# A four-layer graph network: pipelined node stages, and mean-layer sums read straight from the gather ring

### What does this kernel compute?

```python
x = x + L0(h, edge_index, edge_attr)       # GINE, three rounds of messages and an MLP
# L1, mean over incoming edges
agg = segment_sum(h[src], dst);  deg = segment_sum(1, dst)
x = x + (agg / max(deg, 1)) @ W_l + b_l + h @ W_r
# L2, attention by 4 heads, summed over src
H = h @ W;  s = exp(leaky(H_s[src] + H_t[dst]) - max)
x = x + elu(segment_sum(s / denom * H[dst], src) + h @ residual_projection)
# L3, GATv2 over dst with self loops, output normed over the whole matrix
x = x + L3(h, edge_index)                  # needs x_l = h @ W_l, x_r = h @ W_r
```

### What was edited?

In `edges_mean` ACT's copy, its register loads and its wait for `ready` are gone. PE loads slot and group into registers itself, waits for `ready`, and reads the group's rows from the ring slot; the slot is freed by `seg`, the end of the matmuls.

`node_mean` and `node_gat` are written out for all 14 rounds. In `node_mean` a slot of the program does five different rounds at once: transpose of `acc` for round s+1, product with `W_l` for s, transpose of the normed rows for s-3, result products for s-4. The degree's reciprocal is taken for all nodes at once and applied to the product. Rows are normed by `bn_stats` and by ACT's scaled `Relu`; SP loads x; the residual goes out through DVE, the clearing of `acc` moves from DVE to POOL. In `node_gat` two rounds form a pair with one `Sqrt`; the own logits become matmuls with one column; x is saved without elu's -1, which `node_out` takes off its bias once; the loads of `load_d` go to POOL's queue within `node_gat`, and that stage is dropped.

The diff, cut to its core (headings stand for the function and engine):

```diff
 def edges_mean(nc, k, t):
...
-                    await_(sp, s, s["copied"], ends[f % 16])
+                    await_(sp, s, s["seg"], ends[f % 16])
                     sp.sem_inc(s["free"], 1)
...
-            act.wait_ge(s["one"], 1)
             counts = 0
             for st in range(GSTEPS):
-                if st % 8 == 0:
-                    slots, groups = steps_of(act, regs, k, st)
-
-                await_(act, s, s["ready"], groups[st % 8])
-                if st >= 4:
-                    act.wait_ge(s["seg"], st - 3)
-                nc.scalar.copy(msg[:, st % 4, :, 0:P + 1],
-                               rows[:, ds(slots[st % 8], 1), :, 0:P + 1].rearrange("p a u f -> p (a u) f")
-                               ).then_inc(s["copied"], 1)
...
+            regs = some_registers(pe, "ctl_mean", 16)
+            pe.wait_ge(s["one"], 1)
             for st in range(GSTEPS):
-                group_sums(nc, pe, s, seg, hot, msg, st, P + 1, "copied")
+                if st % 8 == 0:
+                    slots, groups = steps_of(pe, regs, k, st)
+                pe.wait_ge(s["hot"], st + 1)
+                await_(pe, s, s["ready"], groups[st % 8])
+                if st >= 4:
+                    pe.wait_ge(s["accd"], st - 3)
+                for u in range(G):
+                    ins = nc.tensor.matmul(seg[:, st % 4, 0:P + 1], hot[:, st % 4, u, :],
+                                           rows[:, ds(slots[st % 8], 1), u, 0:P + 1].rearrange("p a f -> p (a f)"),
+                                           start=u == 0, stop=u == G - 1)
...
@@ node_mean, DVE @@
+            def join(i):
+                dve.wait_ge(s["prod"], MEAN_SUM[i])
+                nc.vector.tensor_tensor(part[:, :, :], blocks(prod_all), along(rdeg[:, i * NB:(i + 1) * NB], P), ALU.mult
+                                        ).then_inc(s["scaled"], 1)
+                dve.wait_ge(s["scaled"], i + 1)
+                dve.wait_ge(s[f"x_in{i % 3}"], 16 * (i // 3 + 1))
+                if i >= 4:
+                    dve.wait_ge(s[f"x_out{i % 4}"], 16 * (i // 4))
+                nc.vector.tensor_tensor(x1[:, i % 4], x[:, i % 3], part[:, :, :], ALU.add).then_inc(s["summed"], 1)
+                dve.wait_ge(s["summed"], i + 1)
+                ln_measure(nc, s, dve, i, x1[:, i % 4], st, mv, sd)
+
+            def keep_res(i):
+                dve.wait_ge(s["prod"], MEAN_RES[i])
+                if i >= 2:
+                    dve.wait_ge(s[f"out{i % 2}"], 32 * (i // 2))
+                nc.vector.tensor_copy(res[:, i % 2], blocks(prod_all)).then_inc(s["resd"], 1)
...
+            for slot in MEAN_SLOTS:
+                if real(slot):
+                    join(slot)
...
+                if real(slot - 1):
+                    ln_scale(nc, s, dve, slot - 1, mv, sd)
+                if real(slot - 4):
+                    keep_res(slot - 4)
+                if real(slot - 5):
+                    i = slot - 5
+                    dve.wait_ge(s["tab_in"], 2 * i + 2)
+                    nc.vector.tensor_copy(hx[:, i * NB:(i + 1) * NB, :], tabw[:, i % 2, :, P:wide]).then_inc(s["hx"], 1)
...
@@ node_mean, GpSimd @@
+        def _(pool):
+            pool.wait_ge(s["turned"], MEAN_TURN_A[NR - 1])
+            pool.wait_ge(s["wa"], 3)
+            nc.gpsimd.memset(k.acc[:, :], 0.0).then_inc(s["cleared"], 1)
...
@@ node_mean, ScalarE @@
+            for slot in MEAN_SLOTS:
+                if real(slot - 1):
+                    ln_root(nc, s, act, slot - 1, sd)
+                if real(slot + 1):
+                    i = slot + 1
+                    copy(MEAN_TURN_A[i], aT[:, i % 2, :], MEAN_SUM[i - 2] if i >= 2 else 0)
...
+                    if i >= 2:
...
+                    ln_relu(nc, s, act, i, x1[:, i % 4], sd, h[:, i % 2])
+                if real(slot - 3):
+                    i = slot - 3
+                    copy(MEAN_TURN_H[i], hT[:, i % 2, :], MEAN_RES[i - 2] if i >= 2 else 0)
...
@@ node_mean, TensorE @@
+                    pe.wait_ge(s["copied"], MEAN_TURN_A[i])
+                    if i >= 1:
+                        pe.wait_ge(s["scaled"], i)
+                    if i >= 5:
+                        pe.wait_ge(s["resd"], i - 4)
+                    for b in range(NB):
...
+                if real(slot - 3):
+                    i = slot - 3
+                    pe.wait_ge(s["hn"], NB * (i + 1))
+                    pe.wait_ge(s["copied"], MEAN_TURN_H[i] - 1)
...
+                if real(slot - 4):
+                    i = slot - 4
+                    pe.wait_ge(s["copied"], MEAN_TURN_H[i])
+                    pe.wait_ge(s["cols"], 1)
+                    if i >= 1:
+                        pe.wait_ge(s["tab_in"], 2 * i)
+                        pe.wait_ge(s["resd"], i)
+                    pe.wait_ge(s["scaled"], min(i + 5, NR))
+                    for b in range(NB):
...
@@ node_gat, GpSimd @@
+            idx, loc, row, ends = k.tables_dram
+            pool.dma_start(k.idx[:, :], idx).then_inc(s["tables"], 16)
...
@@ node_gat, ScalarE @@
+            def results(i):
+                act.wait_ge(s["sides"], i + 1)
+                if i >= 2:
+                    act.wait_ge(s[f"out{i % 2}"], 16 * (i // 2))
+                nc.scalar.copy(tab[:, i % 2], blocks(pv)).then_inc(s["tabbed"], 1)
+                nc.scalar.copy(k.xr[:, i * (NB * P):(i + 1) * (NB * P)], rv).then_inc(s["righted"], 1)
+                act.wait_ge(s["zmm"], i + 1)
+                if i >= 1:
+                    act.wait_ge(s["own"], i)
+                nc.scalar.activation(leaky[:, :], zv, ACT.Relu, scale=0.8).then_inc(s["leaky"], 1)
+
+            act.wait_ge(s["low"], 1)
...
+            for p in range(PAIRS + 2):
+                if 1 <= p <= PAIRS:
+                    act.wait_ge(s["var"], p)
+                    nc.scalar.activation(sd[:, (p - 1) % 2, 1, :], sd[:, (p - 1) % 2, 0, :], ACT.Sqrt).then_inc(s["std"], 1)
+                if p >= 2:
+                    results(2 * p - 3)
+                if p < PAIRS:
+                    exp(2 * p)
+                    exp(2 * p + 1)
+                if 1 <= p <= PAIRS:
+                    relu(2 * p - 2)
+                    copy(2 * p - 2)
+                    relu(2 * p - 1)
+                    copy(2 * p - 1)
+                    results(2 * p - 2)
...
@@ node_gat, TensorE @@
+            for p in range(PAIRS):
+                if p >= 1:
+                    own_logits(2 * p - 1)
+                turn(2 * p)
+                turn(2 * p + 1)
+                sides(2 * p)
+                sums(2 * p)
+                sides(2 * p + 1)
+                own_logits(2 * p)
+                sums(2 * p + 1)
+            own_logits(NR - 1)
...
@@ node_out, layers @@
+            once(nc.vector.tensor_scalar(lnb[:, :], lnb[:, :], -1.0, None, ALU.add))
...
     node_gat(nc, k, t)
-    move_tables(nc, k, "load_d", False)
```

More of the change, by code:

```diff
@@ L1241, in edges_mean @@
 def edges_mean(nc, k, t):
-    with phase(nc, "mean", "ready free one lined hot copied seg accd lists bit keyed histo signs sorted lent turned taken "
+    with phase(nc, "mean", "ready free one lined hot seg accd lists bit keyed histo signs sorted lent turned taken "
                "listed counts sums", soft=slot_counts()) as (block, s, sb, ps):
         rows = sb("rows", [P, RING, G, W])
-        hot, msg = sb("hot", [P, 4, G, P]), sb("msg", [P, 4, G, W])
+        hot = sb("hot", [P, 4, G, P])
         seg, line = ps("seg", [P, 4, 512]), ps("line", [P, 512])
@@ L1419, in _ @@
             dve.wait_ge(s["counts"], 2)
-def node_mean(nc, k, t):
[L1425 to L1432, removed]
-        wl, wrp = sb("wl", [P, P]), sb("wrp", [P, P])
[L1434 to L1438, removed]
+MEAN_SLOTS = range(-1, NR + 5)
@@ L1518, in _ @@
-            once(nc.vector.tensor_scalar(ht[:, BLOCKS - 1, :], ht[:, BLOCKS - 1, :], padmask[:, 0:1], None, ALU.add))
+            def join(i):
[9 more added lines that the diff above has]
+                ln_measure(nc, s, dve, i, x1[:, i % 4], st, mv, sd)
@@ new lines, in relu, with copy @@
+            def relu(i):
+                if i >= 1:
+                    act.wait_ge(s["turned"], i)
+                act.wait_ge(s["nrm"], i // 2 + 1)
+                for b in range(NB):
+                    c = i % 2 * NB + b
+                    nc.scalar.activation(h[:, b, :], acc_at(k, i)[:, b, :], ACT.Relu, bias=sd[:, i // 2 % 2, 3, c:c + 1],
+                                         scale=sd[:, i // 2 % 2, 2, c:c + 1]).then_inc(s["hn"], 1)
+            def copy(i):
+                act.wait_ge(s["turned"], i + 1)
+                if i >= 2:
+                    act.wait_ge(s["own"], i - 1)
+                nc.scalar.copy(hT[:, i % 2, :], tv).then_inc(s["copied"], 1)
@@ L1881, in _, with turn @@
         @blk.tensor
         def _(pe):
-            pe.wait_ge(s["w"], 48)
-            pe.wait_ge(s["top"], 1)
-            nc.tensor.transpose(small[0:1, 0:P], top[:, :], k.ident[:, :]).then_inc(s["row"], 1)
-            pe.wait_ge(s["top"], 2)
```

(24 more changed lines are left out.)

415 lines of the change are left out of this document (231 added, 184 removed).

### What did one profiled run look like?

How to read it: one execution, slowest core, us unless ns; L and a number is a source line. 1 busy time by engine, 2 the same in 40 slices (tenths; PEclk the granted TensorE clock), 3 DMA queues, 4 the chain that set the end, 5 groups by cost and what they waited for, 6 DMA issues and landing times. The chain is left out here.

```text
span 14696.3 us, 204272 instructions
## 1 busy us (share of the span) xinstructions
PE 9341.1 (64%) x58309; PEld 8645.5 (59%) x58309; DVE 7347.8 (50%) x16058; ACT 4277.7 (29%) x8385; POOL 9433.8 (64%) x10256
## 2 busy tenths in 40 slices
PE   2666666666666666666444444677776288888682
PEld 2655665655665555554444443577775288888681
DVE  5333334333334333334544443555555477777776
ACT  4222223222223222233533221122222122222351
POOL 1777773777773777762777770577775077777672
PEclk7788888888777888886555555677787589999896
DMA  2333332333332333322222222222222133333462
GB/s 68 106 106 106 106 105 75 106 106 106 106 98 81 106 106 105 106 79 71 53 53 53 53 53 65 53 55 55 55 55 57 50 107 107 106 107 106 138 174 78
DMA packets 776792, 1278.84 MB, mean 87 GB/s; under 512 B 193237, under 2 KB 365305, under 8 KB 775199
## 3 DMA queue, kind: packets, MB, share of 16 engines
q0 software_dynamic: 309888, 653.01, 17.7%
q1 hardware_dynamic: 465860, 613.17, 13.9%
HBM read 1087.70 MB, written 177.73 MB: 86 GB/s over the span
## 5 line engine op out<-in xcount | busy, mean ns | idle before, releaser
L1167 POOL DMA_INDIRECT gine_rows<-table,idx x4692 | 4435.9, 945 | 1973.9 <-issue 1429.4
L1205 PE MATMUL gine_bond<-gine_w,gine_edge 128*128 128x128 f32 x11712 | 2093.9, 335 | 2168.3 <-ACT gine_edge L1184 2167.6
L1205 PEld LDWEIGHTS gine_bond<-gine_w,gine_edge 128*128 128x128 f32 x11712 | 1818.9, 237 | 2394.9 <-ACT gine_edge L1184 2331.2
L1221 DVE TENSOR_TENSOR gine_msg<-gine_rows,gine_bond 128x512 f32<-128x512 f32 x1464 | 1003.8, 686 | 2382.5 <-PE gine_bond L1205 2366.8
L1288 POOL DMA_INDIRECT mean_rows<-table,idx x1564 | 1490.0, 953 | 813.0 <-issue 813.0
L1120 PE MATMUL gine_seg<-gine_msg,gine_hot 128*128 128x128 f32 x11712 | 2003.5, 329 | 0.0
L1184 ACT COPY gine_edge<-gine_ring 128x512 f32 x1464 | 899.9, 615 | 3621.0 <-SPq L1151 3552.5
L1120 PEld LDWEIGHTS gine_seg<-gine_msg,gine_hot 128*128 128x128 f32 x11712 | 1890.5, 245 | 0.0
L1949 POOL DMA_INDIRECT acc<-table,idx x1564 | 1482.2, 948 | 562.5 <-issue 476.2
L1629 POOL DMA_INDIRECT gat_rows<-table_gat,idx x1564 | 1480.9, 947 | 489.1 <-issue 489.1
L1120 PE MATMUL mean_seg<-mean_msg,mean_hot 128*128 128x129 f32 x3904 | 918.4, 414 | 1032.2 <-issue 926.1
(11 more groups left out here) (423 smaller groups left out, 15578.8 us busy)
## 6 DMA issues: line engine op xcount, KB each, us to landing
gine_ring<-in_edge_t SPq DMA_DIRECT2D x1173, 256.0 KB
rows_dram<-acc SPq DMA_DIRECT2D x391, 256.0 KB
xr<-rows_dram SPq DMA_DIRECT2D x391, 256.0 KB
gine_rows<-table,idx POOLq DMA_INDIRECT x4692
mean_rows<-table,idx POOLq DMA_INDIRECT x1564
gat_rows<-table_gat,idx POOLq DMA_INDIRECT x1564
acc<-table,idx POOLq DMA_INDIRECT x1564
table<-mlp_z SPq DMA_DIRECT2D x42, 448.0 KB, 3.6
```

What stands on the lines that cost most here:

```text
L1167: pool.indirect_dma_start(rows[:, q, u, :], None, k.table, bass.IndirectOffsetOnAxis(ap=k.idx[:, g * G + u:g * G + u + 1], axis=0)).then_i ...
L1205: ins = nc.tensor.matmul(bond[:, n % 2, u * P:(u + 1) * P], edge[:, n % 3, u * P:(u + 1) * P], w[:, :], start=True, stop=True)
L1221: nc.vector.tensor_tensor(msg[:, st % 4], rows[:, ds(slot, 1)].rearrange("p a u f -> p (a u) f"), bond[:, st % 2, :].rearrange("p (u f) -> ...
```

### How long did it take before?

| | us |
|---|---|
| median of 3 runs (14664.19 to 14668.44) | 14665.32 |
| the profiled execution | 14698.09 |
| its span, first to last instruction | 14696.3 |
| mean layer's edge stage, `edges_mean` | 1975 |
| `node_mean` | 421 |
| `node_gat` | 478 |

### What happened to the run time?

Change in run time: -3.4%.

The changed kernel takes 14171.62 us (median of 4 runs, 14169.12 to 14182.06) beside 14665.86 for the kernel before: a ratio of 0.9664 (95% interval 0.9647 to 0.9681), 494 us less. 14220 was forecast, with a range of 14145 to 14320: the sign and the range held, and the gain is 49 us larger than its working gave.

A forecast was written before the change was run, and what follows sets the result against it. POOL bounds the mean layer's edge stage, chains of successive rounds the node stages. 14698.1 - 1 - 244 - 193 - 7 = 14253 us profiled; with the median 32.8 lower, 14220, range 14145 to 14320.

The forecast's parts named there:

- The mean layer's copy: Mean layer's edge stage: removed ACT copies lie hidden beside POOL's gathers; -1 us, between -2 and +10.
- node_mean: Node stage after the mean layer: interleaved rounds at 9.8 us a slot; -247 us, net -244 with the clearing's cost.
- The loop at the high clock: node_mean: at full clock the loop through the one bank pair `prod` ends last, 8.5 us a slot.
- The lock: node_mean: POOL's clearing of acc holds DVE by a shared port; 3 to 6 us remain, taken +3.
- node_gat and load_d: node_gat at 34 us a pair of rounds, -193 us; load_d's stage dropped, -7 us.
- load_d alone: Between node_gat and the next stage: load_d goes, a barrier of about 3 us stays; -7 us.
- Low clock: Rival: TensorE stays at its low clock in the new stages, 13.0 us a slot, 41 a pair; 14302 us, chance 15%.
- full clock: Rival: TensorE at full clock almost throughout the new node stages, -265 - 240 - 8; 14152 us, chance 11%.
- The unclosed pipe: Rival: single PSUM pair and SP's one queue make longer loops in the node stages; 14416 us, chance 8%.
- The PE-bound mean layer: Rival: PE, not POOL, sets the mean layer's edge stage; at 5.2 us a step 14810 us, chance 2%.
- The signs: Expected in the profile: mean layer unchanged, node_mean 160 to 190 us, PEclk above 0.75, node_gat 270 to 300, 14 table loads.

The follow-up runs named there:

- only_mean_read: Kernel before with only the mean layer's part (TensorE reads the ring by register, ScalarE's 488 copies gone): 14696.57 us beside 14694.06, ratio 1.0002.
- mean_twice: Changed kernel with every matmul of the mean layer's sums issued twice, the second into an unused part of the same PSUM bank: 0.9663 of the kernel before.
- clear_late: Changed kernel with POOL clearing acc only after DVE's last variance steps in node_mean: 0.9655 of the kernel before, stage 142.6 us.
- two_relus: Changed kernel with h in two buffers in node_gat and both norms of a pair ahead of the copies on ScalarE: 0.9652 of the kernel before, stage 233.0 us.
- load_d_back: Changed kernel with load_d as a stage of its own again: 0.9659 of the kernel before, the changed kernel beside it 0.9660.
- unpiped: Changed kernel with node_mean still unrolled, but every slot doing all steps of one round: 0.9771 of the kernel before, stage 309.0 us.
- own_on_dve: Changed kernel with node_gat's own logits back on DVE in four passes a round: 0.9631 of the kernel before, stage 205.8 us.

### Why was the prediction right, step by step?

- **The mean layer's copy** (-1 forecast): 0 within 0.1%. The ground given, that POOL sets the stage and PE idles half of it, is what `only_mean_read` and `mean_twice` show.
- **node_mean** (-244 forecast, -267 measured). Its loop was named rightly and its slot mis-sized: 9.8 taken, 7.8 measured. The clock was taken as 0.85 and is 0.95 in the middle. The loop at the high clock, put at 8.5, is 7.8: the passes have the durations of their rows, but the small steps take 0.4 instead of 0.8 and the hops half of what was put. (The copy of the residual, for whose lower bound of 0.6 no row stood, takes 1.09.) Nine slots took 75.8 us with the lock in one of them, against 88 and 3 for the lock; the four last ones 19.7 against 24; the first results ended 45.4 us after the first DMA instead of 48.6. That is the 23 us.
- **The lock** (+3 forecast): +6. By the Trainium skill (SBUF — State Buffer, section "SBUF: two separate sides") the engine that comes second to the shared port pair, in a mode that uses it, blocks until the other's instruction ends, so DVE could have lost up to 11 us. The trace agrees that the wait lasts to the end of POOL's instruction, but of DVE's work only the variance step was held, with the reciprocal queued behind it: sums of two tensors, statistics and a copy of 56 columns (0.20) passed beside the clearing, and in `clear_late` the copy out of PSUM. What the prediction left out is that PE came back from the wait at its low level.
- **node_gat and load_d** (-200 forecast, -233 measured). The six pairs took 172.7 us (one of 23.3, five of 29.9) instead of 204; the start and the end came out within 4 us (the first `Sqrt` 32.3 us after the first DMA, 31 by the prediction's terms; from the last one to the next stage 45.5 against 49). That the loop goes through ACT's order is shown by `two_relus`. The mis-sized term is the clock: one mean level (0.75) was used for all of PE's terms. The granted mean was lower, 0.66, and the pair still faster, because on the loop the first products (3.2 us), the own logits behind them (3.4) and most of the second products (4.3) had the high level or came near to it; only the sums between them (3.33) and the transposes (1.73) paid the low one. The rest of the low level fell to one-column products that lie beside ACT's `Exp` and norm. How the 233 us divide between unrolling, pairs and the cheaper norm was not run.
- **load_d alone** (-7 forecast). At its place it saved 7.0 us: from the last `Sqrt` to the next stage's first DMA 45.4 us, with `load_d` back 52.4. Its price stands at the start of the stage, where the prediction had put it (13 us until the weights are there; 14.9 measured, 10.0 without the tables). So the sum was right, but the -7 is not what hiding the loads is worth: that is the 1.3 us of `load_d_back`, less than the 2.7 us by which equal stages differ.
- **The rivals.** Low clock: 0.86 granted, it fell for `node_mean`; in `node_gat` the mean did stay low (0.66), at 29.9 us a pair instead of 41. The "full clock" case with 14152 came nearer than the forecast. Its own terms give less than was stated (six pairs of 28 us make -229 and not -240, nine slots of 8.5 and four last ones of 4.9 about -261 and not -265), so about 14168, which is the measured time within noise; but its reason holds for `node_mean` alone; in `node_gat` the number was met by luck, since the clock stayed low in the mean and it happened that most of the loop's own terms escaped it. The unclosed pipe: it closed, and `unpiped` shows what rounds one after another would have cost, 160 us in this stage alone. The PE-bound mean layer fell even with doubled work.
- **The signs.** The mean layer, PEclk in `node_mean`, the long step beside the clearing and the table loads (13, 14 named) came as named. Both stages were shorter than named: 149 us (160 to 190 named) with slots of 7.8 (9 to 11), and 251 us (270 to 300) with pairs of 29.9 (31 to 37). Both errors go the same way, and the range held because its lower end was taken from the full-clock case.

### What carries over to other kernels?

Both node stages, in which no engine was half busy, were chains. In `node_mean` writing the rounds out helped some (107 us with the other edits), giving each engine another round in the same slot helped more (160 us), and TensorE was granted 0.86 instead of 0.59 in the denser stage. Taking a copy off an engine that was not the stage's bound bought nothing, though it was 276 us of busy time. Before work is moved to an idle engine or queue, look at what it shares with the busy ones, here the port with DVE (6 us) and the DMA with the stage's first loads (5 us), and at whether the new engine's part lies on the loop: the own logits on TensorE did, and cost 45 us.

### What did the runs show of the hardware that was not expected?

- Doubling TensorE's matmuls in the mean layer made most of them faster: the median one took 275 ns instead of 422, with a granted clock of 0.83 instead of 0.57.
- TensorE's clock fell while it worked without a wait. In the changed `node_gat` two instructions of the one-column products take 0.36 us, then 0.57 in the same run of them, and the wide sums right after are at the low level (3.33 us instead of 1.67):

```profile
11065.25 0.36 PE L2056 MATMUL ngat_z<-ngat_attc,ngat_leaky 128*128 128x1 f32 x2
11065.48 0.49 PE L2055 MATMUL ngat_z<-ngat_low,ngat_hT 128*128 128x1 f32 x2
11065.83 0.57 PE L2056 MATMUL ngat_z<-ngat_attc,ngat_leaky 128*128 128x1 f32 x2
11066.25 3.33 PE L2048 MATMUL ngat_z<-ngat_hT,ngat_both 128*128 128x512 f32 x4
```

Whether the narrow products themselves are the reason was not separated from other causes; without them (`own_on_dve`) the stage's granted clock was 0.67, but with far less work on PE.
